# K's high parts brought to PSUM by TensorE, K loaded four parts ahead, fours transposed one item later, W's loads behind a transposition

## The edit

TensorE makes the copy of `k_hi` in PSUM by a product with an fp32r identity, in place of ScalarE. Four K parts are in flight in place of three. From the second chunk on the fours 3, 4, 5 and 6 are transposed behind the items 4, 12, 20 and 30 in place of 3, 11, 19 and 29. The loads of W1 and W2 also wait for the transposition of four 6 of the last chunk.

```diff
-FOUR_AT = (-12, -8, -4, 3, 11, 19, 29, 42)
+FOUR_AT = (-12, -8, -4, 4, 12, 20, 30, 42)
 FIRST_FOUR_AT = (-1, -1, -1, 3, 11, 17, 28, 39)
-K_AHEAD = 3
+K_AHEAD = 4
...
+        identity_r = sb("identity_r", [P, P], F32R, split_phase)
...
                     if c == CHUNKS - 1 and p == 3:
+                        sp.wait_ge(transposed, c * FOURS + FOURS - 1)
                         sp.wait_ge(t_done, c * N_ITEMS + w_items)
                         sp.dma_start(w1_raw[:], w1.rearrange("(k p) n -> p k n", p=P)).then_inc(w1_loaded, 16)
...
+            def show_k(n):
+                pe.wait_ge(k_rounded, n + 1)
+                if n >= T_SLOTS:
+                    pe.wait_ge(k_split_done, n - T_SLOTS + 1)
+                steps = min(8, NS - 8 * n)
+                for first in range(0, steps, 4):
+                    last = pe.matmul(k_in_psum(n)[:, first:first + 4, :].rearrange("p s n -> p (s n)"), identity_r[:],
+                                     k_part(k_hi, n)[:, first:first + 4, :].rearrange("p s n -> p (s n)"), start=True, stop=True)
+                last.then_inc(k_shown, 1)
+
+            pe.wait_ge(identity_rounded, 1)
+            for n in range(K_FIRST):
+                show_k(n)
+            done = K_FIRST
             turns, fours = 0, 0
             for c, q in fours_at(-1):
                 transpose_four(c, q, turns)
                 fours += 1
+                while done < K_BEHIND_FOUR[q]:
+                    show_k(done)
+                    done += 1
...
             def round_k(n):
                 act.wait_ge(k_loaded[n], 16)
                 act.activation(k_part(k_hi, n), k_part(k_raw, n), ACT.Copy).then_inc(k_rounded, 1)
-                act.wait_ge(k_rounded, n + 1)
-                if n >= T_SLOTS:
-                    act.wait_ge(k_split_done, n - T_SLOTS + 1)
-                act.activation(k_in_psum(n), k_part(k_hi, n).bitcast(F32), ACT.Copy).then_inc(k_shown, 1)
...
+            act.wait_ge(constants, 3)
+            act.activation(identity_r[:], identity[:], ACT.Copy).then_inc(identity_rounded, 1)
             for n in range(K_FIRST):
                 round_k(n)
```

More of the change, by code:

```diff
@@ L296, in build @@
         product = sb("product", [P, PRODUCT_SLOTS, 4, CHUNK], F32, pair_phase)
+        split_phase = ExitStack()
+        identity_r = sb("identity_r", [P, P], F32R, split_phase)
+        split_phase.close()
         z_stage = sb("z_stage", [P, 2, CHUNK], F32, pair_phase)
@@ L349, in build @@
         k_rounded = sem("k_rounded")
+        identity_rounded = sem("identity_rounded")
         k_shown = sem("k_shown")
```

## The computation

```python
e = stack([tbl_f[ids[:, f]] for f in range(32)], axis=1)      # 2048 x 32 x 64, gathered rows
p, q = e[:, row], e[:, col]                                   # the 496 pairs row < col of 32 fields
z = einsum('bni,oni,bno->bn', p, kernel, q)                   # kernel 64 x 496 x 64, drawn for the pairs
h = concatenate([z, dense_ctx], axis=1)                       # 2048 x 512
h = maximum(h @ W_top1 + b_top1, 0)                           # 512 x 512
h = maximum(h @ W_top2 + b_top2, 0)                           # 512 x 256
y = h @ W_top3                                                # 256 x 1
```

## Where the time went without the edit

| | |
|---|---|
| median of 3 runs | 751.35 us (751.28 to 751.63) |
| the profiled execution | 752.42 us, its span 750.6 us |
| granted TensorE clock | 1.0 |
| busy PE / PEld | 700.4 us (93%) / 457.9 us (61%) |
| busy DVE / ACT / POOL | 647.3 us (86%) / 580.3 us (77%) / 494.3 us (66%) |
| chain that ended last | PE 65%, POOL 20%, issue 7%, DMA 4%, ACT 2% |

### One profiled run, no edit

How to read it: one execution, slowest core, us unless ns; L and a number is a source line. 1 busy time by engine, 2 the same in 40 slices (tenths; PEclk the granted TensorE clock), 3 DMA queues, 4 the chain that set the end, 5 groups by cost and what they waited for, 6 DMA issues and landing times.

```text
span 750.6 us, 20814 instructions
## 1 busy us (share of the span) xinstructions
PE 700.4 (93%) x7392; PEld 457.9 (61%) x7392; DVE 647.3 (86%) x600; ACT 580.3 (77%) x3817; POOL 494.3 (66%) x522
## 2 busy tenths in 40 slices
PE   0049999999999999999999999999999999999998
PEld 0036666666666666666666666666666665667886
DVE  3559999999999999999999999999999999894411
ACT  6859885898769995999589958985898768994642
POOL 6777777777777777777777777777777777330000
DMA  7742222323222132213321322232223225062000
GB/s 226 219 112 63 50 70 55 69 56 70 57 63 63 35 84 70 63 28 69 88 54 41 70 66 60 56 70 56 70 56 70 56 63 144 12 211 62 10 1 0
DMA packets 48800, 53.29 MB, mean 71 GB/s; under 512 B 14964, under 2 KB 35828, under 8 KB 48696
## 3 DMA queue, kind: packets, MB, share of 16 engines
q1 hardware_dynamic: 32312, 35.16, 17.2%
q0 software_dynamic: 16384, 16.81, 10.6%
HBM read 31.07 MB, written 4.20 MB: 47 GB/s over the span
## 4 chain that ended last, share of the span: by engine, by line
PE 65%; POOL 20%; issue 7%; DMA 4%; ACT 2%; DVE 1%; SPq 1%; POOLq 0%; DVEq 0%
PE t_ps L567 28%; PE z_ps L579 17%; POOL landing L507 16%; PE t_ps L557 7%; POOL nat L507 4%; PE x_ps L536 3%; DMA k_raw<-kern 3%; PE t_ps L617 2%; PE t_ps L619 2%; PE t_ps L618 2%; PE t_ps L635 1%; PE t_ps L633 1%; PE t_ps L634 1%; DVE k_lo L779 1%; DMA landing<-tbl,ids_sb 1%
## 5 line engine op out<-in xcount | busy, mean ns | idle before, releaser
L507 POOL DMA_INDIRECT landing<-tbl,ids_sb x384 | 362.9, 945 | 117.0 <-issue 116.1
L692 ACT ACTIVATE product<-product 128x64 f32<-128x64 f32 x1792 | 429.5, 247 | 8.4 <-DVE product L819 8.4
L819 DVE TENSOR_TENSOR product<-t_ps,xt 128x1024 f32<-128x1024 f32 x352 | 417.4, 1217 | 21.1 <-PE t_ps L567 18.4
L692 ACT ACTIVATION_READ_ACCUMULATOR product<-product 128x1 f32 x1792 | 345.6, 193 | 0.0
L567 PE MATMUL t_ps<-x_hi,k_hi 64*128 64x256 f32 x1536 | 240.3, 310 | 10.4 <-DVE k_lo L779 10.4
L567 PEld LDWEIGHTS t_ps<-x_hi,k_hi 64*128 64x128 f32 x1536 | 145.2, 186 | 168.7 <-DVE product L819 98.3
L567 PE MATMUL t_ps<-x_hi,k_lo 64*128 64x256 f32 x1536 | 216.9, 279 | 0.0
L567 PE MATMUL t_ps<-x_lo,k_hi 64*128 64x256 f32 x1536 | 216.5, 279 | 0.0
L579 PE MATMUL z_ps<-product,selector 128*32 128x512 f32 x1536 | 204.4, 604 | 0.0
L507 POOL DMA_INDIRECT nat<-tbl,ids_sb x128 | 121.1, 946 | 40.0 <-issue 37.2
L567 PEld LDWEIGHTS t_ps<-x_hi,k_lo 64*128 64x128 f32 x1536 | 146.2, 187 | 1.7
(11 more groups left out here) (48 smaller groups left out, 458.0 us busy)
## 6 DMA issues: line engine op xcount, KB each, us to landing
xe<-xt SPq DMA_DIRECT2D x128, 64.0 KB
xe<-xt SPq DMA_DIRECT2D x64, 128.0 KB
k_raw<-kern SPq DMA_DIRECT2D x15, 512.0 KB, 4.8
landing<-tbl,ids_sb POOLq DMA_INDIRECT x384
z_raw<-z_scratch SPq DMA_DIRECT2D x4, 1024.0 KB, 7.0
nat<-tbl,ids_sb POOLq DMA_INDIRECT x128, 2.4
z_scratch<-z_stage SPq DMA_DIRECT2D x8, 256.0 KB
z_scratch<-z_stage SPq DMA_DIRECT2D x32, 32.0 KB
```

The source lines that it names most:

```text
L507: pool.indirect_dma_start(out=to[:, t, a, :], out_offset=None, in_=tables[f][:, :], in_offset=bass.IndirectOffsetOnAxis(ap=ids_sb[:, c * T ...
L692: last = act.activation(place, place, ACT.Copy, accum_out=z_nat[:, c % 2, t, row:row + 1])
L819: dve.tensor_tensor(out, t, x, op=ALU.mult).then_inc(products_done, 1)
```

## On the chip

Run time went up by 2.6%.

The changed kernel takes 771.35 us (median of 6 runs, 770.23 to 772.35), against 751.49 us of the kernel before in the same session: the ratio is 1.0263, with a 95% interval of 1.0251 to 1.0274, so it is 2.6% slower. The forecast was 757.5 us, with a range up to 761.5 us. The profiled execution after has a span of 769.7 us, 19.1 us more than before.

A forecast was written before the change was run, and what follows sets the result against it. Bounds: the load, rounding, copy and split loop until 48.57 us, then TensorE, with VectorE and the gathers close. 751.35 - 5.5 (start) - 1.9 (gather stall) + 14 (later fours) = 757.9, taken as 757.5 us; 8 in 10 between 749.3 and 761.5.

The forecast's parts named there:

- The mechanism: At item 7 of each later chunk, TensorE waits 1.2 us for four 3's low part; the same at item 15.
- the size of the loss per chunk: Low-part waits at items 7, 15, 23 and 33: up to 2.6 us a chunk, 2.0 counted, 14 us in seven chunks.
- the discount: Of up to 2.6 us a chunk of TensorE waits for low parts, the forecast counted only 2.0.
- The start: Load loop before the first contraction: about 2.2 us a part in place of 2.7, first contraction about 5.5 us earlier.
- The forecast's half of ScalarE's price: At the start, copying to PSUM on TensorE costs perhaps half of what the copy cost on ScalarE.
- the forecast's other side: VectorE's backlog hides the stalls, gathers make the start worthless, only 1.87 us go: 749.4 us; chance of faster 0.16.
- The wait for the gather beside W's load: Last chunk, ahead of four 6: the 1.87 us stall for a gather landing late while W was loading goes.

## Review

### Why the prediction had the direction and missed the size

**The main cause.** The kernel is 19.9 us slower because the fours 3 to 6 (a four is the gathered rows of four fields) are transposed one item later, while VectorE still makes their low parts, by its split, behind the product of the item after; TensorE stands until the split is done. With only the four later positions put into the kernel before, it took 776.4 us against 751.7 us. With the positions taken back in the changed kernel, it took 751.0 us, and with the fours left late but VectorE splitting one product earlier, 750.5 us.

**The mechanism was forecast, and holds.** The forecast said that TensorE would stand 1.2 us at item 7, since only item 6 (0.7 us) is left between the end of item 5 and item 7, where VectorE needs 1.23 us for item 5's product and 0.68 us for the split. The trace shows 1.31 us there, and 1.29 us for four 4 (at the transposition of the natural sums, which waits for the same low part and comes before item 15; the forecast had it at item 15, at the same price).

**The step that failed: the size of the loss per chunk.** The forecast allowed 1.2 us each for the fours 3 and 4 and 0.1 us each for the fours 5 and 6, "up to 2.6 us a chunk", and counted 2.0, or 14 us in seven chunks. The period grew from 78.71 to 82.27 us, by 3.56 us, or 24.9 us in seven chunks. From one transposition to the next, in one chunk of each trace, with the item (0.71 us) and the sum (1.0 us) that only change sides taken out:

| us | before | after | moved work | lost |
|---|---|---|---|---|
| four 2 to 3 | 10.33 | 11.04 | +0.71 | 0.00 |
| 3 to 4 | 10.01 | 11.41 | 0 | 1.40 |
| 4 to 5 | 10.58 | 11.72 | 0 | 1.14 |
| 5 to 6 | 11.42 | 13.14 | +1.00 | 0.72 |
| 6 to 7 | 15.83 | 14.41 | -1.71 | 0.29 |

So the term was short by 1.56 us a chunk: 0.6 us by the discount from 2.6 to 2.0, 0.8 us at the fours 5 and 6 (1.01 us in place of 0.2), and 0.14 us at the fours 3 and 4 (2.54 us in place of 2.4).

First, the discount. The forecast gave no reason for it, and nothing hid a part of the waits. TensorE was busy for 80.00 of 80 us in every stretch of the kernel before from 140 to 620 us. The run in which VectorE splits one product earlier has its fours at the same items and no wait for a low part; its steps from four 3 to four 7 take 9.82, 10.38, 12.61 and 14.04 us. Against these steps the late splits cost 1.59, 1.34, 0.53 and 0.37 us, each somewhat more than the wait itself: behind a wait of 1.31 us a contraction took 0.90 us in place of 0.81.

The Trainium skill's page "Perfetto Trace Analysis" (section "Identifying the Most-Contended Engine") warns that matmul busy time says little of how near TensorE is to its peak. By that rule the 80.00 us do not mean a full engine; this trace agrees that it is no peak, as LDWEIGHTS (TensorE's weight loads) is busy for some 51 of those 80 us. With the split moved ahead the period was 78.43 us, 0.28 us under the kernel before, though TensorE shows no gap in either. But as a sign that a new wait on TensorE is not hidden it held: TensorE's 20.2 us of waits for low parts stand in a loss of 24.9 us (7 x 3.56).

Second, the fours 5 and 6. The waits were priced one by one, each as if VectorE stood ready, and at 0.1 us where the forecast's own terms (1.23 + 0.68 us of VectorE against an item of 0.7 us and a sum of 1.0 us) give 0.2. At four 5 VectorE doesn't stand ready: it was in an unbroken run of three earlier products, from 397.32 us on, and took item 21's product at 400.71 us, where TensorE had ended its contraction at about 400.4 us. TensorE then started item 23 at 402.67 us, 1.24 us after item 22, where 0.81 us is usual: 0.43 us late, of which the view of waits lists 0.27. Four 6's split ended at 415.53 us, and item 33, the first that reads it, began 1.08 us after item 32, 0.27 us late, which that view does not list:

```profile
414.59 0.39 PE L574 MATMUL t_ps<-x_hi,k_hi 64*128 64x256 f32 x2
...
415.29 0.28 PE L574 MATMUL t_ps<-x_lo,k_hi 64*128 64x256 f32 x2
415.67 0.50 PE L564 MATMUL t_ps<-k_hi,x_hi 64*128 64x512 f32 x2
```

With only the fours 3 and 4 late the kernel took 763.6 us, so that the fours 5 and 6 are worth 7.7 us of the whole.

Put with 3.56 us, the forecast's own sum is 751.35 - 5.5 - 1.9 + 24.9 = 768.9 us; with the 3.9 us that were left of the start, 770.5 us, against 771.35 us measured.

**The start.** Forecast: the first contraction 5.5 us earlier. Measured: 4.46 us (48.57 to 44.11 us), 3.9 us at the second chunk. The size was near, and the start is not the same in every run: the four profiled runs with the new start had the first contraction at 43.84 to 45.42 us, the two with the old one at 48.57 and 49.41 us. The chain at the start of the changed kernel shows what holds it (start us, us, what): four 1's transposition lets SyncE issue the fill of `xe`, 3.8 us of issues, and only behind them K's part 14 is loaded, rounded, brought to PSUM by two products (1.24 us, where ScalarE's copy took 1.04) and split. The forecast's half of ScalarE's price for TensorE's products was too low. TensorE ran slowly at the start: the four transpositions of a four took 1.11 us at 17.21 us, and 0.66 us later. What the products gain is that ScalarE is free for the next part.

```profile
28.97 0.87 PE x_ps L543 x4
...
30.97 0.56 SPq L438
...
34.19 0.60 SPq L443
...
34.83 5.02 DMA k_raw<-kern
...
39.87 1.06 ACT k_hi L689
...
40.98 1.24 PE t_ps L604 x2
...
42.24 1.83 DVE k_lo L802 x2
```

**What the forecast's other side got right.** It said that without the new waits the gathers would pace the last chunk and make the earlier start worthless. With the fours put back the start was 4.7 us earlier and the last four 2 was transposed at 594.29 us, as before (594.13 us); the time was 751.0 us against 751.7 us, not distinguishable. GpSimd issues a gather every 1.25 us, 80.0 us for a chunk's 64, where TensorE's items need 78.7 us. It issued the last gather of that four 2 at 591.61 us before and at 591.21 us with the fours put back, and the four was transposed 2.5 us after the issue in the kernel before: with the same delay it could not have been transposed before about 593.7 us, my estimate, however early TensorE came. In that run the lead went before that into waits of 1.53 and 2.37 us for two gathers and into 1.5 us at a lower granted clock (0.57) behind the second. The 749.4 us of that other side would have needed VectorE to hide the new waits, which it did not.

**The wait for the gather beside W's load.** Forecast: its 1.87 us go. They do: no wait stands ahead of four 6 in the last chunk, neither in the change nor with the fours put back, where it is transposed at 636.64 us and not at 638.41 us. The later loads of W were not needed for it in the changed kernel, where TensorE comes later anyway: with only the later fours in the kernel before, the wait was gone as well.

### What to carry to other kernels

Where a transposition or another producer moves in one engine's order, write down the whole loop through the other engines: which instruction of the second engine stands ahead of the answer in its own order, and what that one waits for. Here a move of one item turned an answer 0.6 us early into one 1.3 us late, because item 5's product, which itself waited for TensorE, stood ahead of the split; letting the split pass it gave all of it back. On an engine whose rows show no idle time, count such a wait in full, and the smaller ones behind it too, times the number of chunks. And before a shorter start is booked as a gain, look for a slower stream (here 80.0 us a chunk of gathers beside 78.7 us of items) that will take it back.

### What was not expected of the hardware

The record of TensorE's granted clock did not always agree with its rows. In the changed kernel it reads 1.00 in all of the first 57 us; with only the fours put back, which acts from the second chunk on, it reads 0.69 and 0.77 in the second and third of these stretches, a mean between the levels 2.4 and 1.2 GHz (stretch, its length, busy us and instructions of PE, PEld, DVE, ACT, POOL, granted clock, DMA share, GB/s):

```profile
0.00:19.00 19.00, 7.18 (x14) 3.22 (x14) 6.52 (x9) 8.18 (x10) 13.09 (x19) 1.00 0.87 263
19.00:38.00 19.00, 10.39 (x25) 5.90 (x26) 10.75 (x11) 9.67 (x11) 14.17 (x16) 0.69 0.82 232
38.00:57.00 19.00, 15.39 (x148) 10.52 (x146) 14.92 (x15) 10.25 (x61) 14.38 (x16) 0.77 0.35 84
```

But TensorE was equally slow in both. Two pairs of products of the changed kernel, at the first contraction and 6 us later:

```profile
44.49 0.42 PE L574 MATMUL t_ps<-x_hi,k_lo 64*128 64x256 f32 x2
...
50.54 0.28 PE L574 MATMUL t_ps<-x_hi,k_lo 64*128 64x256 f32 x2
```

and the same with the fours put back, where the record reads 0.50 from 44 to 46 us and 1.00 from 48 us on:

```profile
44.22 0.42 PE L574 MATMUL t_ps<-x_hi,k_lo 64*128 64x256 f32 x2
...
48.96 0.28 PE L574 MATMUL t_ps<-x_hi,k_lo 64*128 64x256 f32 x2
```

All six profiled runs have such pairs of 0.41 or 0.42 us at the start, the kernel before too, whose record reads 1.00. So the recorded 1.00 at the start does not show the full clock; the lengths of the rows do. The first contraction began at 43.84 us in the one run and at 44.11 us in the other.

A gather's landing was also less even than its issue. The last gather of four 2 was issued 2.5 us before the transposition in the last chunk of the kernel before, but with the fours back TensorE already waited 1.53 us for one at 275.54 us and 2.37 us at 435.36 us, both times 4.0 us after the issue of the last. What delays these two landings stays open; no run was made for it.

The wait of 2.37 us cost more than itself: the granted clock was 1.00 ahead of it and 0.57 in the 4 us behind it, which took 1.5 us more. With the split moved ahead a wait of 2.49 us, ended at 435.17 us, was followed by a clock of 0.60 and 1.6 us more. The waits of 1.3 us that the change brings had no such effect: after the start no such pair of products in its trace took over 0.4 us.
